# Attention weights loaded a turn ahead, loops written out, a copy moved in front of the relu

## What was changed

The load of w_raw for turn `it + 1` is issued at the start of `main(it)`, behind a wait for the w_lo of turn `it`, instead of in `early(it + 1)`. The loops over batches, turns and expert tiles become Python loops, so each engine's program is written out, and wait values are constants. VectorE's step of the output projection no longer waits for s_mh. In the expert stage ScalarE copies the transposed rows of the next tile, and issues the load behind it, before the relu.

```diff
--- before.py
+++ after.py
@@ -772,7 +772,7 @@
                         index = index + TURNX
                     if present:
 
-                        do[kind](b * TURNS + k + shift, arg, index, b - 1 if isinstance(k, int) and k == 0 else b)
+                        do[kind](b * TURNS + k + shift, arg, index, b - 1 if k == 0 else b)
                     elif main or prev:
 
                         do["no_misc"](index)
@@ -786,12 +786,12 @@
 
             window(name, do, 0, -1, prev=False, main=False, new_batch=True)
             window(name, do, 0, 0, prev=False)
-            with eng.Fori(0, BATCH - 1) as b:
-                with eng.Fori(1, TURNS - 1) as k:
+            for b in range(BATCH - 1):
+                for k in range(1, TURNS - 1):
                     window(name, do, b, k)
                 window(name, do, b, TURNS - 1, new_batch=True)
                 window(name, do, b + 1, 0)
-            with eng.Fori(1, TURNS - 1) as k:
+            for k in range(1, TURNS - 1):
                 window(name, do, BATCH - 1, k)
             window(name, do, BATCH - 1, TURNS - 1, nxt=False)
             window(name, do, BATCH - 1, TURNS, main=False, nxt=False)
@@ -815,7 +815,7 @@
             sp.dma_start(ident[:], a["ident"]).then_inc(s_c, 16)
 
             sp.wait_ge(s_go, 5)
-            with sp.Fori(0, BATCH) as b:
+            for b in range(BATCH):
                 def double(it, j, index):
 
 
@@ -844,32 +844,32 @@
                             "(p m) -> p m", p=P)[:, 0:NEAR]
                         sp.dma_start(near[n][:, SEQ - NEAR:], src).then_inc(s_nl[j], 16)
 
+                def load_turn(it):
+
+                    if it > 0:
+                        sp.wait_ge(s_ws, it * 3)
+                    sp.dma_start(w_raw[:], a["w_qkv"][it % TURNS]).then_inc(s_wl, 16)
+
                 def early(turn):
 
                     it = b * TURNS + turn
-
-                    if isinstance(turn, int):
-                        sp.wait_ge(s_mf, b * BMISC + 1)
-                    else:
-                        sp.wait_ge(s_mf, b * BMISC + TURNX + NHEAD + (turn - 1) * MISC + 3 + 2)
-                    sp.dma_start(w_raw[:], a["w_qkv"][bass.ds(turn, 1)].rearrange(
-                        "o p k n -> (o p) k n")).then_inc(s_wl, 16)
                     load_near(it, turn, 0)
                     double(it, 0, head_index(b, turn, 11))
 
                 def main(turn):
                     it = b * TURNS + turn
+                    if it + 1 < BATCH * TURNS:
+                        load_turn(it + 1)
                     load_near(it, turn, 1)
                     double(it, 1, b * BMISC + TURNX + NHEAD + turn * MISC + 3)
 
                     sp.wait_ge(s_mf, b * BMISC + TURNX + NHEAD + turn * MISC + 7 + 2)
                     for j in range(BODY):
-                        sp.dma_start(wo[j][:], a["wo"][bass.ds(turn * BODY + j, 1)].rearrange(
-                            "o p n -> (o p) n")).then_inc(s_wo, 16)
-
-                early(0)
-                main(0)
-                with sp.Fori(1, TURNS) as turn:
+                        sp.dma_start(wo[j][:], a["wo"][turn * BODY + j]).then_inc(s_wo, 16)
+
+                if b == 0:
+                    load_turn(0)
+                for turn in range(TURNS):
                     early(turn)
                     main(turn)
 
@@ -1141,7 +1141,8 @@
 
             def misc_use(it, m, index, rows_b):
                 kind, j, c = tasks[m]
-                dve.wait_ge(s_mh, index + 1)
+                if kind != "wo":
+                    dve.wait_ge(s_mh, index + 1)
                 cols = slice(c * CH, (c + 1) * CH)
                 if kind == "q":
                     ins = nc.vector.scalar_tensor_tensor(Q[j][1][:, cols], misc[:], -DH ** -0.5,
@@ -1465,7 +1466,7 @@
                 buf = info(sp, 3, tile, WBUFS - 1)
                 expert = info(sp, 5, tile, NE - 1)
 
-                if not isinstance(tile, int):
+                if tile > 0:
                     sp.wait_ge(s_y, tile)
 
                 sp.wait_ge(s_w[r], loads * 16)
@@ -1481,7 +1482,7 @@
             load_b2(1, 1)
             load_weights(info(sp, 4, 0, NE - 1), 2, 1)
             load_ahead(0, 0, 1)
-            with sp.Fori(0, (TILES - 1) // 2) as turn:
+            for turn in range((TILES - 1) // 2):
                 for n in range(2):
                     tile = turn * 2 + n + 1
                     load_ahead(tile, 1 - n, turn + 1 + n)
@@ -1538,7 +1539,7 @@
             turn_x(0, 0, 1)
             hidden(0, 0)
             turn_x(1, 1, 1)
-            with pe.Fori(0, (TILES - 3) // 2) as turn:
+            for turn in range((TILES - 3) // 2):
                 for n in range(2):
                     tile = turn * 2 + n
                     hidden(tile + 1, 1 - n)
@@ -1592,18 +1593,18 @@
             load_b1(2, 0)
             copy_x(1, 1)
             load_x(3, 1)
-            with act.Fori(0, (TILES - 3) // 2) as turn:
+            for turn in range((TILES - 3) // 2):
                 for n in range(2):
                     tile = turn * 2 + n
+                    copy_x(tile + 2, n)
+                    load_x(tile + 4, n)
                     relu(tile + 1, 1 - n, turn + 1 + n)
                     act.wait_ge(s_hc, tile + 4)
                     load_b1(tile + 3, 1 - n)
-                    copy_x(tile + 2, n)
-                    load_x(tile + 4, n)
             for tile in range(TILES - 3, TILES - 1):
-                relu(tile + 1, (tile + 1) % 2, (tile + 1) // 2 + 1)
                 if tile + 2 < TILES:
                     copy_x(tile + 2, tile % 2)
+                relu(tile + 1, (tile + 1) % 2, (tile + 1) // 2 + 1)
 
             for i in range(2):
                 act.wait_ge(s_x[i], 16 * (SLOTS // 2))
@@ -1677,13 +1678,13 @@
 
                 dve.wait_ge(s_w[r], loads * 16)
 
-                if not isinstance(tile, int) or tile >= 2:
+                if tile >= 2:
                     dve.wait_ge(s_h, tile - 1)
                 nc.vector.tensor_copy(w1[r][:], weights[:, bass.ds(buf * WE, DK * DFF)]).then_inc(s_w1, 1)
 
             place_w1(0, 0, 1)
             place_w1(1, 1, 1)
-            with dve.Fori(0, (TILES - 3) // 2) as turn:
+            for turn in range((TILES - 3) // 2):
                 for n in range(2):
                     place_w1(turn * 2 + n + 2, n, turn + 2)
                     add_b2(turn * 2 + n, n, turn + 1)
```

## The computation

```python
q, k, v = (x @ W.T split into 16 heads of 64)
attn = q @ k.T * 64 ** -0.5 + bias(bucket of the relative position)
attn = softmax(where(causal, attn, -inf))
x = x + (attn @ v, heads side by side) @ Wo.T
...
probs = softmax(xt @ Wr + br); gate = max(probs); idx = argmax(probs)
h1 = maximum(xt @ W1[e] + b1[e], 0)        # 8 experts, 256 -> 1024
ye = h1 @ W2[e] + b2[e]                    # 1024 -> 256
x = x + ye of the chosen expert * gate
```

## Where the time went without the edit

| what | value |
|---|---|
| median time | 2358.01 us |
| profiled execution: time / span | 2360.42 / 2358.5 us |
| busy: TensorE matmul, weight load, VectorE, ScalarE, GpSimd | 1957.8, 1610.9, 1438.4, 1228.8, 939.9 us |
| instructions in the profile | 41222 |
| load of w_raw, from issue to landing, 16 times | median 4.4 us |
| cast w_hi<-w_raw, 16 times | median 1472 ns |
| DMA queues of kind instruction | 1.00 MB in 61 packets and 0.77 MB in 95 |
| 876.00:964.00, a turn of attention | TensorE busy 77.94 us, granted clock 0.94 |
| 2100.00:2310.00, expert tiles | TensorE busy 203.13 us, granted clock 1.00 |

### Its profile

How to read it: one execution, slowest core, us unless ns; L and a number is a source line. 1 busy time by engine, 2 the same in 40 slices (tenths; PEclk the granted TensorE clock), 3 DMA queues, 4 the chain that set the end, 5 groups by cost and what they waited for, 6 DMA issues and landing times. The chain is left out here.

```text
span 2358.5 us, 41222 instructions
## 1 busy us (share of the span) xinstructions
PE 1957.8 (83%) x10738; PEld 1610.9 (68%) x10739; DVE 1438.4 (61%) x2938; ACT 1228.8 (52%) x2773; POOL 939.9 (40%) x1278
## 2 busy tenths in 40 slices
PE   7787685469999899999898999889999861999991
PEld 4465473348778777778777778778778630888881
DVE  5576576347677776677776777777777753122212
ACT  2533422147677666677666677667667620333330
POOL 1122122235555554555554555555555515000005
PEclk9797787589999999999999999999999985999996
DMA  8000000042332332332332332332422105333224
GB/s 276 0 0 0 0 0 0 19 103 50 91 76 48 91 77 50 86 80 49 88 79 52 86 80 49 89 78 50 101 69 56 35 4 191 114 108 100 87 85 154
DMA packets 87252, 168.40 MB, mean 71 GB/s; under 512 B 18840, under 2 KB 62649, under 8 KB 85689
## 3 DMA queue, kind: packets, MB, share of 16 engines
q1 hardware_dynamic: 72648, 152.83, 25.1%
q0 software_dynamic: 3072, 8.39, 1.1%
q10 hardware_dynamic: 11376, 5.41, 0.8%
HBM read 134.21 MB, written 21.89 MB: 66 GB/s over the span
## 5 line engine op out<-in xcount | busy, mean ns | idle before, releaser
L899 POOL TENSOR_TENSOR recip<-total,minus_one 128x1 f32<-128x1 f32 x512 | 283.4, 553 | 531.3 <-ACT probs L1040 526.0
L1040 ACT ACTIVATE probs<-scores,low 128x128 f32<-128x128 f32 (+7 forms) x512 | 382.9, 748 | 87.3 <-PE misc L1014 56.9
L1133 DVE TENSOR_TENSOR pt_lo<-turned,pt_hi 128x512 fp32r<-128x512 f32 (+2 forms) x640 | 385.7, 608 | 67.5 <-ACT pt_hi L1048 64.2
L902 POOL TENSOR_SCALAR probs<-probs,recip 128x128 f32<-128x128 f32 (+7 forms) x512 | 384.4, 751 | 105.7 <-POOL recip L899 105.5
L1127 DVE CUSTOM_DVE_ANT_0 scores<-scores,near 128x128 f32<-128x128 f32 (+7 forms) x512 | 389.0, 760 | 56.8 <-PE scores L955 55.0
L1048 ACT CAST pt_hi<-turned 128x512 fp32r<-128x512 f32 (+2 forms) x640 | 333.8, 522 | 136.5 <-PE turned L965 127.3
L965 PE MATMUL turned<-ident,probs 128*128 128x128 f32 x2304 | 385.6, 277 | 12.3 <-POOL probs L902 6.1
L965 PEld LDWEIGHTS turned<-ident,probs 128*128 128x128 f32 x2304 | 286.5, 142 | 68.1 <-DVE pt_lo L1133 16.6
L984 PE MATMUL outs<-pt_hi,v 128*128 128x512 f32 (+2 forms) x640 | 283.9, 444 | 57.1 <-DVE o_t L1139 48.7
L954 PE MATMUL scores<-k_hi,q 128*128 128x512 f32 (+2 forms) x768 | 284.9, 371 | 28.4 <-issue 15.0
L955 PE MATMUL scores<-k_lo,q 128*128 128x512 f32 (+2 forms) x768 | 265.2, 353 | 0.0
(11 more groups left out here) (224 smaller groups left out, 3649.0 us busy)
## 6 DMA issues: line engine op xcount, KB each, us to landing
weights<-in_w_moe SPq DMA_DIRECT2D x41, 2048.0 KB
k_hi<-k_hi SPq DMA_DIRECT2D x96, 256.0 KB, 2.9
k_lo<-k_lo SPq DMA_DIRECT2D x96, 256.0 KB, 4.3
w_raw<-in_w_qkv SPq DMA_DIRECT2D x16, 768.0 KB, 4.4
near<-bias_rows SPq DMA_DIRECT2D x64, 128.0 KB, 2.1
q_swap<-q SPq DMA_DIRECT2D x32, 256.0 KB, 4.9
q<-q SPq DMA_DIRECT2D x32, 256.0 KB, 4.2
q<-q_swap SPq DMA_DIRECT2D x32, 256.0 KB, 3.0
```

Source lines behind the costliest of these rows:

```text
L899: nc.gpsimd.tensor_tensor(recip[:, n:n + 1], total[:, n:n + 1], minus_one[:], ALU.pow).then_inc(s_rc, 1)
L902: nc.gpsimd.tensor_scalar(rows[:], rows[:], recip[:, n:n + 1], 1.0, ALU.mult, ALU.mult).then_inc(s_nm, 1)
L1040: nc.scalar.activation(probs[g][r][:], scores[n % 2][:, 0:width], ACT.Exp, bias=low[:, n:n + 1], scale=-1.0, accum_out=total[:, n:n + 1]). ...
L1133: nc.vector.tensor_tensor(lo[:, cols], turned[m % 2][:, out], hi[:, cols].bitcast(F32), ALU.subtract).then_inc(s_tl, 1)
```

## Timing with the edit

The kernel now needs 2.6% less time.

The changed kernel takes 2295.63 us in the median (2293.64 to 2297.75) against 2357.46 us for the kernel before on the same chip: a ratio of 0.9738, 95% interval 0.9721 to 0.9755, 61.8 us less. The forecast was 2322 us with a range of 2300 to 2344 us, so the gain was larger than the range allowed. The two profiled executions differ by 66.7 us in span, 5 us more than the medians.

The account below looks back on a forecast made before the run. Where the change acts, the core was taken to follow TensorE's in-order queue. Savings of 17 + 5 + 7 + 10 = 39 us, with a few microseconds coming back as other waits, gave 2322 us, range 2300 to 2344 us.

Parts of the forecast that it names:

- The early load, 17 us of waiting and 5 us of clock: Attention turns: w_raw loaded earlier ends ScalarE's cast wait of 19.1 us, 17 us off; less lowered clock after stops, 5 us.
- The loops, "no row shows TensorE waiting on those for long, and I count nothing": Written-out loops: they drop register arithmetic and branches, on which no row shows TensorE waiting long; counted as nothing.
- The copy, "about 10 us go": Expert loop: the copy in front of the relu cuts TensorE's 13.9 us wait for x_t by about 10 us.
- The skipped wait, 7 us: VectorE's additions: without the formal wait for ScalarE's signal, 7 us of the 17.7 us TensorE lost behind them go.
- A few microseconds will come back as other waits: ScalarE and GpSimd are nearly as tight as TensorE, so a few microseconds of the gain return as other waits.
- The strongest way to a slower kernel, waiting for code in written-out programs: Attention and expert loop: fetching about twice the attention code, 3 us in each of 16 turns, gives about 2370 us; slower 0.06.

## Looking back

### Why the prediction was right on the direction and too low on the gain

The kernel became 61.8 us faster, from 2357.46 to 2295.63 us, where 39 us were summed up. Three parts made it; their ratios are those of timed runs to the kernel before. The load of w_raw a turn ahead, alone, brought a ratio of 0.9898, 24 us. The written-out loops, alone, brought 0.9906, 22 us, of which 7.2 lie in the expert tiles. The copy in front of the relu, alone, brought 0.9922, 18 us, all in the expert tiles. The skipped wait, alone, brought nothing (1.0008, 0.9988 to 1.0029). The loops' share in the expert tiles is not paid twice: the copy alone takes that stretch from 302.3 to 283.2 us, and the whole change to 283.1. So the three parts make some 57 us together; the 5 us that are missing lie within their intervals, which are some 6 to 7 us wide to either side.

**The early load, 17 us of waiting and 5 us of clock: right in sum, wrong in the split.** The forecast said that ScalarE's cast would no longer wait 19.1 us and TensorE would stop for less. So it was: with the load alone TensorE's stop in a turn is 1.7 us, where it was 2.4 to 3.6 us and 9.90 us in the first turn, and its waits for VectorE's sum, which frees outs, fell from 44.2 to 25.0 us in the 15 turns between the first and the last cast. But its idle time fell by 10.9 us only, and its busy time by 11 to 16 us, more than the 5 us put down to the clock. Over the 6 us behind the stop the granted clock was 0.50 to 0.75 in all twelve such turns before; with the load alone it was 1.00, the level of 2.4 GHz, in eight, and 0.72, part of the time at 1.2 GHz, in four. The length of the stop alone does not decide it: in the changed kernel stops of 1.7 us were followed by 1.00 in seven turns of twelve, and stops of 2.73 us at the output projection by 1.00 in all three. How much clock the change gives back is therefore in part chance.

**The loops, "no row shows TensorE waiting on those for long, and I count nothing": this is the step that failed.** The waits of the kernel before over 500:1800 us held two rows that priced it:

```profile
PE scores L954 <- issue: 8.7, 5, 4.4
...
POOL recip L899 <- issue: 5.2, 2, 2.7
```

Of TensorE's 8.7 us 8.1, and both of GpSimd's waits, are the two jumps back of the loop over batches: stops of TensorE of 3.75 and 4.36 us, with 8 us at a clock of 0.63 behind the first and of 0.65 behind the second. With the load early, writing out only that loop took the two turns from 90.2 us each to 84.6 and 84.5, and the 15 turns from 1283.4 to 1272.9 us. Writing out the inner and the expert loops too took the 15 turns to 1267.5, about what two like stretches differ by, and the expert tiles from 302.5 to 294.8. There the tile waited for ScalarE, and with the loops written out ScalarE's relu and copy came some 0.2 us earlier in each tile. That the engine waits for code at a jump back over batches is the likeliest reading of "issue" on two engines at once, but it is argued; what is shown is that the stop goes when the jump goes. The Trainium skill, "Runtime: NRT & Kernel Launch", section "Instruction fetch mechanics", says that a taken branch to code outside the pages at hand must fetch it before it goes on; the stops of 3.75 and 4.36 us agree with that, though no row here shows the fetch. The Trainium skill, "Advanced Engine Details and Errata", section "Control Flow Timing", gives about 51 ns for a branch, and about 108 ns for one that compares; the two stops are some 35 to 85 times as long, and the measurement decides.

**The copy, "about 10 us go": the term was mis-sized, 18 to 19 us went.** It was read from TensorE's idle time, 13.9 us less 3.5 at the start. But the time of a tile, 7.81 us, was that of a chain through ScalarE: from the hidden product to the relu, then the copy, then the next hidden product. With the copy in front the chain is open, and TensorE's own work takes 7.25 us. Of the 0.56 us between them only 0.29 us showed as TensorE's idle time; 0.16 us are overlap with the product before, and 0.11 us a hidden product of 3.73 instead of 3.84 us. The weight loads' own waits for the same copy, 29.0 us before, told of more than TensorE's 13.9 did. The Trainium skill, "TensorE: Matmul & The Clock Gate", section "Step-by-step: what each phase is for", says that the drain of one product overlaps the fill of the next; the overlap that comes back agrees with that in kind, but how much of its 0.16 us is drain no run here shows.

**The skipped wait, 7 us: nothing that alone can be measured.** With the wait skipped alone, VectorE's 53.0 us behind ScalarE's signal became 45.2 us behind the product, and TensorE's wait for those additions fell from 17.7 to 15.3 us. The forecast had said that the addition still waits for the product, and had not drawn from it that the term is near zero.

**"A few microseconds will come back as other waits": they did, and more than a few.** With the load alone TensorE's waits for the sum that frees outs fell by 19.2 us, and 8.7 us came back: it waited 9.8 instead of 4.3 us for GpSimd's probabilities, 6.3 instead of 4.5 for VectorE's remainders pt_lo and 13.5 instead of 12.1 for ScalarE's probabilities. Load and loops, for their part, take nothing from each other: the load's 27.1 and the loops' 16.6 us add up to 43.7, and both together took 43.0 us off the 15 turns (1310.5 to 1267.5).

**The strongest way to a slower kernel, waiting for code in written-out programs: it did not come.** The larger queue of kind instruction moved 1.36 MB instead of 1.00, and the changed kernel's attention has one stop of TensorE by "issue" of over 1 us, 6.17 us in the first turn, where the kernel before has 6.31. It was the loop that cost, not its absence.

### What to carry to other kernels

A stop of TensorE can be worth more or less than its idle time: read the granted clock of the microseconds behind it, the overlap with the neighbouring products, and the waits of the weight loads, and look for the engine whose wait comes next, before a term is priced. In a steady loop price the period, by following the chain from one turn of the loop to the next, and not the idle time of one engine. A row that says "issue" with few and long waits is a price too; look at whether it falls on a jump back of a loop, and try that loop alone written out. A formal wait in front of another wait that ends at about the same time was all but free here, and taking it away changed little more than the name of the wait.

### What was not expected of the hardware

A jump back over three windows of attention's code held TensorE for 3.75 and 4.36 us and GpSimd for 2.73 and 2.44 us, while the jump of the inner loop, over one window, left no such stop of TensorE in the timeline. A hidden product of 32 matmuls took 3.84 us behind a wait of the weight loads of 0.47 us and 3.73 us without one, though TensorE's own row showed no idle time in front of the former.
